# Grouped attention: projections in three products of rounded parts, with weights streamed and split in a ring

**Profile.** One profiled execution on the slowest core, in us unless ns is written; L12 is line 12 of the kernel. 1 busy time (PEld: TensorE's weight loads), 2 busy tenths in 40 slices (PEclk: granted clock), 3 DMA queues, 4 the chain that ended last, 5 costly groups with the idle time before them and its releaser, 6 DMA issues. The chain is left out here.

```text
span 2660.2 us, 41674 instructions
## 1 busy us (share of the span) xinstructions
PE 2327.8 (88%) x12420; PEld 1530.2 (58%) x12420; DVE 1606.8 (60%) x5264; ACT 1294.9 (49%) x3755; POOL 1267.1 (48%) x1301
## 2 busy tenths in 40 slices
PE   5999999996899999999999599992688888799992
PEld 4888888884455555555555466551334443566661
DVE  5767676666766766776776443335667763643334
ACT  3444444444656656656666344432266665343332
POOL 2444444440555555655555158871444310048882
PEclk9999999998999999999999689995699999699996
DMA  5000000011000000000000735553000000525554
GB/s 175 1 16 16 16 16 16 16 52 44 1 1 1 1 1 1 2 1 1 1 1 1 259 60 86 86 83 98 0 1 1 1 1 1 209 41 86 86 86 122
DMA packets 72818, 112.30 MB, mean 42 GB/s; under 512 B 11504, under 2 KB 59632, under 8 KB 72240
## 3 DMA queue, kind: packets, MB, share of 16 engines
q0 software_dynamic: 30336, 42.73, 9.8%
q1 hardware_dynamic: 42304, 67.38, 7.4%
HBM read 80.72 MB, written 36.32 MB: 44 GB/s over the span
## 5 line engine op out<-in xcount | busy, mean ns | idle before, releaser
L1220 POOL TENSOR_TENSOR b_sm<-b_sm,b_rden 128x128 f32<-128x128 f32 (+3 forms) x512 | 355.1, 720 | 355.4 <-DVE b_rden L1173 355.3
L1113 ACT ACTIVATE b_sm<-b_sm,b_mn 128x128 f32<-128x128 f32 (+3 forms) x512 | 284.8, 568 | 22.7 <-DVE b_mn L1165 21.6
L1104 ACT ACTIVATE b_pt<-b_t 128x128 f32<-128x128 f32 (+3 forms) x512 | 195.4, 438 | 143.1 <-PE b_t L1042 142.9
L1032 PE MATMUL b_f<-b_k,b_q 64*128 64x128 f32 (+3 forms) x1024 | 209.6, 485 | 28.9 <-DVE b_prod L1154 14.5
L1165 DVE CUSTOM_DVE_ANT_0 b_sm<-b_f,maskB 128x128 f32<-128x128 f32 (+3 forms) x512 | 233.6, 489 | 2.3 <-issue 1.2
L1154 DVE SCALAR_TENSOR_TENSOR b_prod<-b_f,b_sin 32x512 f32<-32x512 f32 x320 | 219.8, 687 | 4.3
L2319 DVE TENSOR_REDUCE c_nm<-c_first 128x2 f32<-128x1024 f32 x128 | 155.2, 1219 | 80.3 <-PE c_first L2053 80.1
L1590 POOL DMA_INDIRECT XN<-rows,m_slots x158 | 156.9, 993 | 94.1 <-issue 46.9
L536 POOL TENSOR_TENSOR a_q<-a_prod 128x512 f32<-128x512 f32 x64 | 81.6, 1275 | 238.8 <-DVE a_prod L424 238.0
L1042 PE MATMUL b_t<-ident,b_sm 128*128 128x128 f32 x1280 | 193.2, 281 | 1.1 <-ACT b_pt L1104 0.8
L1042 PEld LDWEIGHTS b_t<-ident,b_sm 128*128 128x128 f32 x1280 | 142.1, 141 | 87.5 <-issue 60.3
(11 more groups left out here) (327 smaller groups left out, 5232.5 us busy)
## 6 DMA issues: line engine op xcount, KB each, us to landing
WM<-in_m_w_dram SPq DMA_DIRECT2D x4, 3072.0 KB, 17.0
WM<-in_m_w_dram SPq DMA_DIRECT2D x4, 2432.0 KB, 14.3
acc<-in_zeros_dram SPq DMA_DIRECT2D x3, 2176.0 KB, 16.3
n_part<-acc SPq DMA_DIRECT2D x12, 512.0 KB, 8.3
a_wa<-in_a_wa_dram SPq DMA_DIRECT2D x8, 512.0 KB, 4.6
b_w<-in_b_w_dram SPq DMA_DIRECT2D x1, 3072.0 KB, 10.9
XN<-rows,m_slots POOLq DMA_INDIRECT x158, 2.8
X<-in_x_dram SPq DMA_DIRECT2D x4, 512.0 KB, 5.7
```

The source lines that it names most:

```text
L1032: pe.matmul(front_bank(("s", S, head))[:, 0:keys(t)], q_r[r, M % 3, t * P:(t + 1) * P], k_r[r, pg % 2, 0:keys(t)], start=True, stop=True). ...
L1104: act.activation(pt[:, M % 2, head, 0:t + 1, t * P:(t + 1) * P], back_bank(("t", S, head))[:, 0:keys(t)].rearrange("p (k n) -> p k n", n=P ...
L1113: act.activation(sm[:, s, 0:keys(t)], sm[:, s, 0:keys(t)], ACT.Exp, scale=-1.0, bias=mn[:, s:s + 1], accum_out=den[:, s:s + 1]).then_inc(s ...
L1220: pool.tensor_tensor(sm[:, s, 0:keys(t)], sm[:, s, 0:keys(t)], rden[:, s:s + 1].to_broadcast([P, keys(t)]), ALU.mult).then_inc(s_pn, 1)
```

**Old kernel.**

| | before |
|---|---|
| time, median of 3 | 2661.5 us (2661.25 to 2667.8) |
| profiled execution: its time | 2662.34 us |
| its span | 2660.2 us |
| TensorE busy in the span | 2327.8 us (88%) |
| VectorE, ScalarE, GpSimd busy | 1606.8, 1294.9, 1267.1 us |
| projections of q and k in `attention1` (line 1019) | 320 records, 153.7 us busy, mean 604 ns |

**Task.**

```python
h = _rms(x, ln_w)
q = (h @ wq).reshape(B, S, NHEADS, HEAD_DIM)      # 256 -> 32*64
k = (h @ wk).reshape(B, S, KVHEADS, HEAD_DIM)     # 256 -> 8*64
v = (h @ wv).reshape(B, S, KVHEADS, HEAD_DIM)
q, k = _rope(q, k)
...
scores = jnp.einsum('bqhd,bkhd->bhqk', q, k) / np.float32(np.sqrt(HEAD_DIM))
scores = jnp.where(causal[None, None], scores, jnp.float32(-1e+30))
attn = jax.nn.softmax(scores, -1)
o = jnp.einsum('bhqk,bkhd->bqhd', attn, v).reshape(B, S, NHEADS * HEAD_DIM)
x = x + o @ wo
```

**Patch.**

- The normalised input is kept as two rounded parts, `HTp[0]` and the rest `HTp[1]`, made at the end of `attention0` by ScalarE and VectorE.
- A projection of q, k or v becomes three products of rounded parts for each of the two halves of the model dimension: six matmuls in place of two float32 ones.
- The weights of q and k come one projection at a time into a ring of four (`raw`, 128 KB each); ScalarE makes the rounded part and GpSimd the rest, two rotations ahead of use. Those of v and the first four of the ring are loaded and split in the last pass of `attention0`.

```diff
@@ attention0 @@
+                def high_next(n):
+                    raw, parts, loaded = weights_next[n]
+                    act.wait_ge(loaded, 16)
+                    act.activation(parts[0], raw, ACT.Copy).then_inc(s_hi_next, 1)
...
+                    if u >= 5 and not more(i) and alive(i, u, 0):
+                        for n in ((0,), (1, 2), (3, 4))[u - 5]:
+                            high_next(n)
...
-                def copy_low(g):
+                def copy_high(g):
                     act.wait_ge(s_turned, g + 1)
-                    act.activation(c.HT[:, 0, g * SEQ:(g + 1) * SEQ], p_n[g % 2][0][:, :], ACT.Copy, scale=gain[:, 0:1]).then_inc(s_ht0, 1)
+                    for k in range(KD):
+                        act.activation(c.HTp[0][:, k, g * SEQ:(g + 1) * SEQ], p_n[g % 2][k][:, :], ACT.Copy,
+                                       scale=gain[:, k:k + 1]).then_inc(s_ht0, 1)
...
-                def copy_high(g):
-                    dve.wait_ge(s_turned, g + 1)
-                    dve.tensor_scalar(c.HT[:, 1, g * SEQ:(g + 1) * SEQ], p_n[g % 2][1][:, :], gain[:, 1:2], None, ALU.mult).then_inc(s_ht1, 1)
+                def rest(g):
+                    for k in range(KD):
+                        dve.wait_ge(s_ht0, g * KD + k + 1)
+                        own = slice(g * SEQ, (g + 1) * SEQ)
+                        x = dve.scalar_tensor_tensor(c.HTp[1][:, k, own], p_n[g % 2][k][:, :], gain[:, k:k + 1],
+                                                     c.HTp[0][:, k, own].bitcast(F32), ALU.mult, ALU.subtract)
+                    x.then_inc(s_ht1, 1)
...
+                def low_next(n):
+                    raw, parts, _ = weights_next[n]
+                    pool.wait_ge(s_hi_next, n + 1)
+                    pool.tensor_tensor(parts[1], raw, parts[0].bitcast(F32), ALU.subtract)
@@ attention1 @@
+    def rotated_at(S):
+        M, j = S // STEPS_OF, S % STEPS_OF
+        if j == 0 and M + 2 < UNITS:
+            return ROPES["q", M + 2, 0]
+        return ROPES[beside(M)] if j == 1 and beside(M) is not None and beside(M)[0] == "k" else None
...
+                for r in range(B_RAW, len(TURNS)):
+                    if r >= 2 * B_RAW:
+                        sp.wait_ge(s_lo, r - 2 * B_RAW + 1)
+                    sp.dma_start(raw[:, r % B_RAW, :, :], w_dram[ds(weights_of(TURNS[r]), 1)].rearrange("o p k n -> (o p) k n")
+                                 ).then_inc(s_raw[r % B_RAW], 16)
...
+                    if kind != "v" and ROPES[job] >= B_RAW:
+                        pe.wait_ge(s_lo, ROPES[job] - B_RAW + 1)
                     for k in range(KD):
-                        first, last = k == 0, k == KD - 1
-                        if kind == "v":
-                            x = pe.matmul(bank[:, :], c.HT[:, k, b * SEQ + t * P:b * SEQ + (t + 1) * P], w[:, k, :, 1, :],
-                                          start=first, stop=last)
-                        else:
-                            pair, j = (i % B_PAIRS, 0) if kind == "k" else (i % B_UNITS // B_REP, 2 + i % B_REP)
-                            x = pe.matmul(bank[:, :], w[:, k, pair, j, :], c.HT[:, k, b * SEQ:(b + 1) * SEQ],
-                                          start=first, stop=last)
+                        for n, (own, other) in enumerate(((0, 0), (0, 1), (1, 0))):
+                            first, last = k == 0 and n == 0, k == KD - 1 and n == 2
+                            if kind == "v":
+                                x = pe.matmul(bank[:, :], c.HTp[own][:, k, b * SEQ + t * P:b * SEQ + (t + 1) * P],
+                                              parts_v[:, other, k, :, :], start=first, stop=last)
+                            else:
+                                x = pe.matmul(bank[:, :], parts[:, ROPES[job] % B_RAW, own, k, :],
+                                              c.HTp[other][:, k, b * SEQ:(b + 1) * SEQ], start=first, stop=last)
...
+                def high(r):
+                    if B_RAW <= r < len(TURNS):
+                        at = r % B_RAW
+                        act.wait_ge(s_raw[at], r // B_RAW * 16 + 16)
+                        act.wait_ge(s_proj, JOBS[TURNS[r - B_RAW]] + 1)
+                        act.activation(parts[:, at, 0, :, :], raw[:, at, :, :], ACT.Copy).then_inc(s_hi, 1)
...
+                    if rotated_at(S) is not None:
+                        high(rotated_at(S) + 2)
...
+                def low(r):
+                    if B_RAW <= r < len(TURNS):
+                        at = r % B_RAW
+                        pool.wait_ge(s_hi, r - B_RAW + 1)
+                        pool.tensor_tensor(parts[:, at, 1, :, :], raw[:, at, :, :], parts[:, at, 0, :, :].bitcast(F32),
+                                           ALU.subtract).then_inc(s_lo, 1)
...
+                    if rotated_at(S) is not None:
+                        low(rotated_at(S) + 2)
```

More of the change, by code:

```diff
@@ L68, in free_semaphores, with attention0 @@
         self.sems = []
-def attention0(nc, c, wa_dram, wb_dram, wo_dram, later, prefetch, gain):
+def attention0(nc, c, wa_dram, wb_dram, wo_dram, later, prefetch, gain, weights_next):
     PAIRS = A_HEADS // 2
@@ L109, in attention0 @@
         s_wa, s_wb, s_wo = c.s_awa, c.s_awb, c.s_awo
+        s_hi_next = sem("a_s_next_high")
         s_hi_a, s_lo_a, s_hi_b, s_lo_b = sem("a_s_wa_high"), sem("a_s_wa_low"), sem("a_s_wb_high"), sem("a_s_wb_low")
@@ L299, in turn_rows @@
                     if g >= 2:
-                        pe.wait_ge(s_ht0, g - 1)
                         pe.wait_ge(s_ht1, g - 1)
@@ L412, in _ @@
                     if 0 <= u - 3 < BATCH:
-                        copy_low(u - 3)
+                        copy_high(u - 3)
             @block.vector
@@ L525, in _ @@
                     if 0 <= u - 3 < BATCH:
-                        copy_high(u - 3)
+                        rest(u - 3)
                     if 0 <= u - 2 < BATCH and u - 2 >= 2:
@@ L553, in step @@
                         low_a(i + 1)
+                    if u >= 5 and not more(i) and alive(i, u, 0):
+                        for n in ((0,), (1, 2), (3, 4))[u - 5]:
+                            low_next(n)
                     if u == 1 and alive(i, u, 0) and (not isinstance(i, int) or i > 0):
                         low_b(i)
+                def low_next(n):
+                    raw, parts, _ = weights_next[n]
+                    pool.wait_ge(s_hi_next, n + 1)
+                    pool.tensor_tensor(parts[1], raw, parts[0].bitcast(F32), ALU.subtract)
                 def low_a(i):
@@ L892, with weights_of, attention1 @@
 B_UNITS = B_PAIRS * B_REP
-def attention1(nc, c, tables_in, wo_in):
+B_RAW = 4
+B_FIRST = (("k", 0, 0), ("q", 0, 0), ("q", 1, 0), ("q", 2, 0))
+def weights_of(job):
+    kind, i, _ = job
+    pair, j = (i % B_PAIRS, 0) if kind == "k" else (i % B_UNITS // B_REP, 1 + i % B_REP)
+    return pair * (1 + B_REP) + j
+def attention1(nc, c, tables_in, wo_in, w_dram):
     STEPS_OF = TB
@@ L933, in attention1 @@
     ROPES = {job: at for at, job in enumerate(use for use in fronts if use[0] in "kq")}
+    TURNS = list(ROPES)
+    def rotated_at(S):
[3 more added lines that the diff above has]
+        return ROPES[beside(M)] if j == 1 and beside(M) is not None and beside(M)[0] == "k" else None
     with ExitStack() as st:
@@ L943, in sem @@
             return c.sem("b_" + name)
-        w, wo, cos, sin, mask = c.b_w, c.b_wo, c.b_cos, c.b_sin, c.maskB
+        wo, cos, sin, mask = c.b_wo, c.b_cos, c.b_sin, c.maskB
+        raw, parts, parts_v = c.b_raw, c.b_parts, c.b_v_parts
         v_s = c.Y[:, :, :].rearrange("p (b t a) d -> p b t (a d)", b=2, t=TB)
@@ L953, in attention1 @@
         p_y = [pb("y0"), pb("y1")]
-        s_w, s_tab, s_wo = c.s_bw, sem("tables"), sem("wo_loaded")
+        s_tab, s_wo = sem("tables"), sem("wo_loaded")
+        s_raw, s_hi, s_lo = c.s_braw, sem("weights_high"), sem("weights_low")
         s_proj, s_prod, s_rope, s_vc = sem("projected"), sem("read"), sem("rotated"), sem("v_copied")
@@ L1073, in out_proj @@
                         x.then_inc(s_y, 1)
-                pe.wait_ge(s_w, 16)
                 for job in HEAD:
@@ L1127, in copy_v @@
                     act.activation(v_s[:, b % 2, t, :], front_bank(job)[:, :], ACT.Copy).then_inc(s_vc, 1)
+                def high(r):
[4 more added lines that the diff above has]
+                        act.activation(parts[:, at, 0, :, :], raw[:, at, :, :], ACT.Copy).then_inc(s_hi, 1)
                 for job in HEAD[0:TB]:
                     copy_v(job)
+                high(B_RAW)
                 for S in range(LAST):
@@ L1221, in normalise @@
                                            ALU.mult).then_inc(s_pn, 1)
+                def low(r):
[4 more added lines that the diff above has]
+                                           ALU.subtract).then_inc(s_lo, 1)
                 for job in HEAD[TB:]:
                     add(job)
+                low(B_RAW)
                 for S in range(TOTAL + 1):
```

(30 more changed lines are left out.)

**Forecast.** The prediction took TensorE to bound the grouped attention. About 37 us gained on projections less 6 us of added costs gave 31 us, so 2630 us, between 2619 and 2644; faster by over 0.3% with 0.93.

**After the run.** Faster: a run takes 0.64% less time than it did.

| | before | after |
|---|---|---|
| time, medians of the same comparison | 2662.76 us | 2645.22 us |
| ratio (95% interval) | | 0.9936 (0.9921 to 0.9951) |
| span of the profiled execution | 2660.2 us | 2641.8 us |
| grouped attention, first to last matmul | 639.99 to 1475.89 us, 835.90 us | 652.15 to 1461.35 us, 809.20 us |
| of it TensorE busy / idle | 803.36 / 32.54 us | 776.32 / 32.88 us |

The change makes the kernel 17.5 us faster (13 to 21 us by the interval, times 2662.76), about half of the 31 us that were forecast. The stage itself became 26.70 us shorter, but it starts 12.16 us later. These two sum to 14.54 us at the end of the stage (1475.89 - 1461.35). Behind it the same instructions took 1184.3 us before and 1180.5 us after (span less the end of the stage).

The account below looks back on a forecast made before the run.

Parts of the forecast that it names:

- TensorE sets the pace, and what leaves it leaves the time.: Grouped attention, 640 to about 1475 us: TensorE, busy 730.31 of 760.10 us, sets the pace; its savings shorten the time nearly in full.
- A projection costs 1.81 us before and 1.37 to 1.47 after, 33 to 42 us in 96 of them, about 37.: Grouped attention: six rounded records replace four float32 ones, gaining 0.34 to 0.44 us in each of 96 projections, about 37 us.
- The seam costs some 2 us.: Ahead of the grouped attention: ScalarE copies two 128x512 halves, 0.69 us each, and VectorE follows; some 2 us added.
- The splits fall into idle time, with little waiting; at worst each delays a transpose by 0.76 us, 58 us.: Grouped attention: 76 splits on ScalarE and GpSimd, little waiting expected; strongest way to slower: 58 us lost, 2682 us; slower 0.03.
- Up to 0.4 us lost in 16 units where a k is projected beside a q, 3 us.: Grouped attention: VectorE rotates both before its banks are free, so part of the gain becomes a wait, some 3 us.
- The split of the first weights costs 1 us.: Splitting the first weights, ahead of the grouped attention, may cost 1 us.

**Why the prediction was right in direction and missed in size.**

The measured outcome, 17.5 us faster where 31 us were forecast, has one cause on each side. TensorE sets the pace of the grouped attention, and its projections became shorter: with the float32 product put back alone in the changed kernel, the stage took 840.0 us in place of 809.2, so the rounded products are worth 30.8 us (some 29.9 without one projection that ran at a lower granted clock in that execution). Against that stands the seam ahead of the stage, which became 10.7 us longer: with VectorE's second parts moved one turn later, and nothing else changed, 7.9 us of it came back and the ratio to the kernel before went from 0.9936 to 0.9914 (2637.4 us against 2659.5).

- **TensorE sets the pace, and what leaves it leaves the time.** This held. It is idle for 32.5 us of the stage before and 32.9 after; the float32 product put back moved its busy time by 31.2 us and the stage by 30.8.
- **A projection costs 1.81 us before and 1.37 to 1.47 after, 33 to 42 us in 96 of them, about 37.** The mechanism was right, the size too large by a fifth: 30.8 us. After, a projection of q takes 1.55 to 1.57 us and one of k or v mostly 1.49 to 1.50. One of k or v gains 0.33 us. One of q gains 0.25 us by its own start and 0.08 us more because it starts sooner behind the transposes ahead of it (0.63 us in place of 0.71), 0.33 us too. For the 88 projections behind the first eight that is 29 us; the first eight, of which many records run at half pace (0.43 us in place of 0.23, at a granted clock of 0.81 from 652 to 660 us), gained 2.9 us, and some 2 us come back in other gaps of the stage, which were not followed. Both figures of the prediction were read from a pair of projections that follow each other in the first attention. Its first, 1.47 us, starts behind float32 work as those of the stage do, and gave the right gain, 0.34 us. Its second, 1.37 us, follows another rounded one: there the first record takes 0.23 us, where it takes 0.31 to 0.34 behind float32 work. Taking the middle of the two, 0.385 in place of 0.33 us, makes 5 us in 96 projections.
- **The seam costs some 2 us.** This is the step that failed most: it cost 10.7 us. The prediction counted the work at the end, two copies and what follows them, and did not look at who waits for whom in the turns before. Before, ScalarE and VectorE each copied one half, of the same transposes, without the other. After, VectorE's second part needs ScalarE's copy, ScalarE does that copy behind eight normalising passes or four, and VectorE, at its place in the queue, stands for it ahead of the last sequence's sum and of the next offsets, for which ScalarE waits in turn. Its three waits sum to 10.1 us. With the second parts moved one turn later they are 2.2 us. What stays, 2.84 us above the seam before, is about what had been forecast.
- **An in-order queue.** In the trace the sum of the last sequence was ready and started only at 634.49 us, behind VectorE's wait of 4.68 us for a copy that the sum does not use. The Trainium skill, "Perfetto Trace Analysis", section "Tensor Engine Instruction (MATMUL, LD_WEIGHTS)", says that the execution queues of ScalarE, VectorE and GpSimd are strict FIFO; by that 4.68 us the trace agrees.
- **The splits fall into idle time, with little waiting; at worst each delays a transpose by 0.76 us, 58 us.** The first held, nearly, but the sum had no term for it: without any refill of the ring the stage was 2.9 us shorter. In 14 units GpSimd's normalising, behind a split, comes 0.20 to 0.21 us late for the transposes.
- **Up to 0.4 us lost in 16 units where a k is projected beside a q, 3 us.** This did not come: TensorE's wait for VectorE's rotation is 14.5 us before and after. It comes when projections shrink further: with two records each it is 22.9 us.
- **The split of the first weights costs 1 us.** This held: TensorE was 0.58 us behind the kernel before at 581.35 us, ahead of the splits, and 1.45 at 592.62 us behind the first ones, 0.87 us more. A wait of 0.80 us for ScalarE stands there, and it stands there in all kernels with these splits. The 0.58 us ahead of them are no more than executions of the same code differ by at that place (579.85 to 581.35 us).

The sum as it was measured: 30.8 for the products, less 4.1 by which the stage with the float32 product put back lies above the stage before (840.0 against 835.9: some 3 us of ring and splits, and the 0.9 us of the lower clock that the 30.8 hold too), less 10.7 at the seam, less 1.45 ahead of it, is 14.5 us at the end of the stage. Of the 31 us forecast, 8.7 are lost at the seam, 6.2 on the products, 4.1 in the rest of the stage and some 0.4 ahead of the seam; the 3 us of waits beside a k, which did not come, are won back. The two spans differ by 18.4 us; the other 3.9 us are the same later code, which ran that much quicker in this one execution. The medians differ by 17.5 us.

Two float32 matmuls of 128x512 stand as four records of 0.43 us from start to start, 0.86 us a matmul, and a rounded one takes 0.23 us, about a quarter (1 to 3.7). The Trainium skill, "FP8 and Floating Point Precision", section "TensorE Precision Notes", says that a true FP32 product takes four passes through the array; the ratio in the trace agrees, nearly. Three products in place of four passes would take 1.81 us to about 1.36, an estimate from that page; the 1.57 and 1.49 us of the trace are what a projection that stands alone reached.

**What to carry to other kernels.**

When a change makes one engine's step depend on another's in a stage where both work in turns, place the dependent step where its input has been ready for a turn; a step of 1.5 us a sequence cost 8 us because it stood ahead of work that others waited for. Read a unit's price from a place with the same neighbours on its engine: a projection behind another of its kind took 0.1 us less than a lone one, and that made most of the 6 us that the forecast gain was too large. And count the seam of a change as a chain of waits over all its turns and not as the work that it adds at the end.

**What the runs showed of the hardware that was not expected.**

Between neighbours of another kind a projection carries some 0.1 us more at an end, and this is so for rounded and for float32 records. In the steady part of the stage a rounded 128x512 record starts 0.22 to 0.24 us after the one before it, and a float32 one 0.43 us. Behind scores, the first record of a projection takes 0.34 us if rounded and 0.53 if float32; ahead of the products with v, the last takes 0.32 to 0.33 us if rounded and 0.52 if float32. Only behind the transposes the two differ: there the first float32 record takes 0.43 us, and the first rounded one 0.31 us, but it also starts 0.08 us sooner. In the first attention, the second of two rounded projections in a row carries neither end (1.37 us for six records).

The same instructions behind the grouped attention took between 1180.5 and 1184.5 us in six profiled executions; a difference of 4 us in a span is therefore no evidence on a change that acts elsewhere.
